# Four graph-attention layers: the head projections and the row maxima of the first two chunks in one stage

## What was changed

The head projections and the maxima of the first two chunks become one stage. The operands of the first batch's heads and the additive mask are loaded during it, and 33 units (32 blocks of two heads, and one transposition for the shift) are spread over the quarters of batches 2 to 7. Normalized nodes overwrite x, and hT, hi, lo and v are kept in two quarters of 512 nodes each; stores go out by quarters. Half of the copies of v go to ScalarE. In the first stage the last batch has an rstd and a normalized tile of its own, the last two mask tiles are kept after the factors, and GpSimd multiplies the last batch but one by gamma. gat_attention loads the first half of the row ahead of the nodes.

```diff
             def root_h(b):
-                pool.wait_ge(h1_ready, b)
-                norm_root(nc, pool, tmp_h, minus_half[:], rstd_h[:], chain_h, (b + 1) * CHAIN_H, rooted_h)
+                if not last(b):
+                    pool.wait_ge(h1_ready, b)
+                norm_root(nc, pool, tmp_h, minus_half[:], rstd(b), chain_h, (b + 1) * CHAIN_H, rooted_h)
...
+            pool.wait_ge(weights_in, 16 * 7)
+            pool.wait_ge(gamma_done, B - 2)
+            pool.wait_ge(h1_ready, B - 1)
+            nc.gpsimd.tensor_tensor(h1[:], h1[:], gamma[:].unsqueeze(1).to_broadcast([P, T, F]), ALU.mult).then_inc(gamma_done, 1)
...
             def affine(b):
-                dve.wait_ge(h1_ready, b + 1)
-                nc.vector.tensor_tensor(h1[:], h1[:], gamma[:].unsqueeze(1).to_broadcast([P, T, F]), ALU.mult).then_inc(gamma_done, 1)
+                hs = scaled(b)
+                if not (isinstance(b, int) and b == B - 2):
+                    dve.wait_ge(h1_ready, b + 1)
+                    nc.vector.tensor_tensor(hs[:], hs[:], gamma[:].unsqueeze(1).to_broadcast([P, T, F]), ALU.mult).then_inc(gamma_done, 1)
                 dve.wait_ge(gamma_done, b + 1)
                 dve.wait_ge(h_stored, 16 * b)
-                nc.vector.tensor_tensor(h[:, :, 0:F], h1[:], beta[:].unsqueeze(1).to_broadcast([P, T, F]), ALU.add).then_inc(h_ready, 1)
+                nc.vector.tensor_tensor(h[:, :, 0:F], hs[:], beta[:].unsqueeze(1).to_broadcast([P, T, F]), ALU.add).then_inc(h_ready, 1)
...
             def norm_h(b, k):
                 act.wait_ge(rooted_h, b + 1)
-                act.wait_ge(h_ready, b)
+                if not last(b):
+                    act.wait_ge(h_ready, b)
                 for t in range(T):
-                    ins = nc.scalar.activation(h1[:, t, :], h0[k][:, t, 0:F], ACT.Copy, scale=rstd_h[:, t:t + 1])
+                    ins = nc.scalar.activation(scaled(b)[:, t, :], h0[k][:, t, 0:F], ACT.Copy, scale=rstd(b)[:, t:t + 1])
...
                 if last(b):
                     norm_h(b - 1, 1 - k)
-                    keep_mask(b, 0)
                 else:
...
             fs.scalar(nc, act, keep)
-            keep_mask(B - 1, 1)
+            for a in range(2):
+                keep_mask(B - 1, a)
...
             def load(b, k):
-                sp.dma_start(h[:, k], io["h_nodes"][bass.ds(b, 1)].rearrange("one p t f -> p (one t) f")).then_inc(h_loaded[k], 16)
-                for half in range(2):
-                    cols = slice(half * HALF, (half + 1) * HALF)
-                    sp.dma_start(row[:, k, cols], io["u_rows"][bass.ds(b, 1), cols].partition_broadcast(P)).then_inc(row_loaded[k][half], 16)
-                sp.dma_start(flat(x[:, k]), node_tiles(x_in, b)).then_inc(x_loaded[k], 16)
+                load_row(b, k, 0)
+                load_h(b, k)
+                load_row(b, k, 1)
+                load_x(b, k)
...
+class HeadState:
...
+    def place_shift(self, sp, io, chunk, u, c):
+        half = T // CH
+        sp.wait_ge(self.shift_ready, chunk + 1)
+        sp.dma_start(io["shifts"][:], self.mshift[:]).then_inc(self.shift_stored, 16)
+        sp.wait_ge(self.shift_stored, 16 * (chunk + 1))
+        for a in range(2):
+            sp.dma_start(self.qs[u][a][3 * HD:3 * HD + 1, c * BANK:(c + 1) * BANK],
+                         io["shifts"][a * half:(a + 1) * half, :].rearrange("(o t) p -> o (t p)", o=1)).then_inc(self.shift_placed, 16)
...
 def nodes1(nc, io, keep):
+    with ExitStack() as stack:
+        hs = HeadState(Scope(nc, stack, "a1"))
+        nodes1_and_first_maxima(nc, io, keep, hs)
+        heads(nc, io, keep, hs)
...
+def nodes1_and_first_maxima(nc, io, keep, hs):
+    RT = T // CH
+    UNITS = RT * CH
+    TURN = UNITS // 4
+    FIRST = 2
+    units = [(0, n) for n in range(UNITS)] + [(1, n) for n in (*range(TURN), -1, *range(TURN, UNITS))]
+    quarters = CH * (B - FIRST)
+    def due(b, q):
+        j = CH * (b - FIRST) + q
+        return range(j * len(units) // quarters, (j + 1) * len(units) // quarters) if b >= FIRST else range(0)
...
+        hT = s.sb("hT", [P, 2, BANK])
+        hi, lo = s.sb("hi", [P, 2, 2, BANK], F16), s.sb("lo", [P, 2, 2, BANK], F16)
+        v = s.sb("v", [P, 2, 2, 4, 2, HD + 1])
+        qk_ps = s.ps("qk_ps", [P, 3, BANK])
+        v_ps = s.ps("v_ps", [P, BANK])
+        mx_ps = s.ps("mx_ps", [P, 2, BANK])
...
+            def load(b):
+                sp.dma_start(flat(x[b % 2][:]), node_tiles(io["x1"], b)).then_inc(x_loaded[b % 2], 16)
+            def store(b, q):
+                n, k, cols = CH * b + q, q % 2, slice(q * BANK, (q + 1) * BANK)
+                sp.wait_ge(hi_done, 2 * (n + 1))
+                sp.wait_ge(lo_done, 2 * (n + 1))
+                for part, names in ((hi, ("q_hi", "k_hi")), (lo, ("q_lo", "k_lo"))):
+                    for a, m in enumerate(names):
+                        sp.dma_start(io[m][b:b + 1, :, cols].rearrange("one p n -> p (one n)"), part[:, k, a, :]).then_inc(stored[k], 16)
+                sp.wait_ge(v_kept[k], n // 2 + 1)
+                sp.dma_start(io["v"][b:b + 1].rearrange("one g p (q n) -> p (one g) q n", q=CH)[:, :, q],
+                             v[:, k].rearrange("p g t a d -> p g (t a d)")).then_inc(stored[k], 16)
+            def load_mbias(t):
+                sp.dma_start(hs.mbias[:, t, :], io["mask_bias"][t * P:(t + 1) * P, :]).then_inc(
+                    hs.mbias_early if t < 2 * RT else hs.mbias_loaded, 16)
+            load(0)
+            for buf, m in ((wqk[0], "L1_gnn_W_q"), (wqk[1], "L1_gnn_W_k"), (wv, "L1_gnn_W_v")):
+                sp.dma_start(buf[:], io[m][:]).then_inc(weights_in, 16)
+            load(1)
+            for t in range(2 * RT):
+                load_mbias(t)
+            for b in range(B):
+                for q in range(CH):
+                    if q == 0 and 1 <= b < B - 1:
+                        sp.wait_ge(turned, CH * b)
+                        load(b + 1)
+                    store(b, q)
+                    if b >= 2 and q % 2 == 1 and (b - 2) * 2 + q // 2 < T - 2 * RT:
+                        load_mbias(2 * RT + (b - 2) * 2 + q // 2)
+                    if b == 1 and q == 0:
+                        for k in range(2):
+                            sp.wait_ge(stored[k], 16 * PARTS * 2)
+                        hs.load(sp, io, 0, 0)
+                        hs.load_v(sp, io, 0, 0)
+                    if b == 2 and q == 0:
+                        hs.load(sp, io, 0, 1)
+                        hs.load_v(sp, io, 0, 1)
+            hs.place_shift(sp, io, 0, 0, 0)
...
+            def split(b, q):
+                n, k = CH * b + q, q % 2
                 for a in range(2):
+                    c = 2 * n + a
+                    dve.wait_ge(hi_done, c + 1)
+                    nc.vector.tensor_tensor(lo[:, k, a, :], qk_ps[:, c % 3, :], hi[:, k, a, :], ALU.subtract).then_inc(lo_done, 1)
+                if k == 1:
+                    dve.wait_ge(v_done, n + 1)
+                    for g in range(2):
+                        ins = nc.vector.tensor_copy(v[:, k, g, :, :, 0:HD],
+                                                    v_ps[:].rearrange("p (t g a d) -> p g t a d", g=2, a=2, d=HD)[:, g])
+                    ins.then_inc(v_kept[1], 1)
+            def take(i):
+                chunk, n = units[i]
+                dve.wait_ge(mx_scored, i + 1)
+                if n < 0:
+                    nc.vector.tensor_scalar(hs.mshift[:], mx_ps[0:2 * RT, 0, 0:P], -1.0 / SHIFT_UNIT, None,
+                                            ALU.mult).then_inc(hs.shift_ready, 1)
+                    dve.wait_ge(hs.shift_ready, 1)
+                    dve.sem_inc(mx_taken, 1)
+                    return
+                if i == 0:
+                    dve.wait_ge(hs.mbias_early, 16 * 2 * RT)
+                t, kc = RT * chunk + n // CH, n % CH
+                for a in range(2):
+                    last = nc.vector.tensor_tensor_reduce(out=mx_ps[:, a, :], in0=mx_ps[:, a, :],
+                                                          in1=hs.mbias[:, t, kc * BANK:(kc + 1) * BANK], scale=1.0, scalar=-3.0e38,
+                                                          op0=ALU.add, op1=ALU.max,
+                                                          accum_out=hs.mx[:, chunk, a * RT + n // CH, kc:kc + 1])
+                last.then_inc(mx_taken, 1)
+                if n == UNITS - 1:
+                    dve.wait_ge(mx_taken, i + 1)
+                    nc.vector.tensor_reduce(hs.mrow[:], hs.mx[:, chunk], AX.X, ALU.max).then_inc(hs.rows_done, 1)
+            dve.wait_ge(consts_ready, 2)
+            stats(0)
+            shifts(0)
+            for b in range(B):
+                if b + 1 < B:
+                    stats(b + 1)
+                for q in range(CH):
+                    if CH * b + q >= 2:
+                        dve.wait_ge(stored[q % 2], 16 * PARTS * ((CH * b + q) // 2))
+                    split(b, q)
+                    if q == 0 and b + 1 < B:
```

(98 more changed lines are left out.)

## What the kernel has to compute

```python
# x: (8, 2048, 128); adj: (2048, 2048); each layer: x = x + gnn(relu(layernorm(x)), adj)
# layer 0: one-head attention with a layer norm inside
h = layernorm((x * node_weights + node_bias + x) @ W) * gamma + beta
e = leaky_relu((h @ a1)[:, :, None] + (h @ a2)[:, None, :], 0.2)
out0 = elu(softmax(where(adj > 0, e, -9e15)) @ h + h)
# layer 1: four heads of 32
q, k, v = x @ W_q, x @ W_k, x @ W_v
scores = where(adj == 0, -inf, q @ k^T / sqrt(32))
out1 = concat_heads(softmax(scores) @ v) @ W_o + b_o
# layer 2: mean over the neighbours; layer 3: one-head attention as in layer 0, without its norm
```

## Baseline

| what | value |
|---|---|
| median of three runs | 3738.05 us |
| profiled execution, its own time | 3732.08 us |
| its span | 3730.3 us |
| busy, TensorE matmul | 3448.8 us (92%) |
| busy, VectorE | 3115.5 us (84%) |
| busy, ScalarE | 1724.5 us (46%) |
| busy, GpSimd | 1773.3 us (48%) |
| granted TensorE clock, mean | 0.959 of full speed |

### One profiled run, no edit

The page is one execution under the profiler, slowest core; times in us unless marked ns, Lnnn a source line. Parts: engine busy times, 40 slices in busy tenths (PEclk is TensorE's granted clock), DMA queues, the critical chain, the costliest instruction groups (busy, mean ns, idle before and its releaser), DMA issues. The chain is left out here.

```text
span 3730.3 us, 60307 instructions
## 1 busy us (share of the span) xinstructions
PE 3448.8 (92%) x21132; PEld 1823.1 (49%) x21147; DVE 3115.5 (84%) x7053; ACT 1724.5 (46%) x3546; POOL 1773.3 (48%) x828
## 2 busy tenths in 40 slices
PE   5669999684999999999999999999997999699999
PEld 4669999551111111111111111111115899699999
DVE  6868888667999999999999999999965776477777
ACT  7821111371666666666666666666662444300100
POOL 2400000111888888888888888888891111000000
PEclk8779999895999999999999999999998999899999
DMA  6522121264011100111001110011003332211220
GB/s 231 202 98 85 54 86 52 99 248 172 5 28 28 28 24 11 28 28 28 22 13 28 28 28 7 26 30 28 5 5 104 107 115 81 119 48 56 88 82 28
DMA packets 59727, 240.72 MB, mean 65 GB/s; under 512 B 11696, under 2 KB 14128, under 8 KB 45232
## 3 DMA queue, kind: packets, MB, share of 16 engines
q1 hardware_dynamic: 59440, 236.91, 18.4%
HBM read 151.80 MB, written 85.07 MB: 63 GB/s over the span
## 5 line engine op out<-in xcount | busy, mean ns | idle before, releaser
L1342 POOL TENSOR_TENSOR a_w<-a_w,keep_mask_t 128x1024 f32<-128x1024 f32 x768 | 1631.9, 2151 | 350.0 <-ACT a_w L1327 349.9
L1327 ACT ACTIVATE a_w<-a_sc_ps 128x512 f32<-128x512 f32 x2048 | 1111.4, 595 | 778.1 <-PE a_sc_ps L1244 776.5
L1276 DVE CUSTOM_DVE_ANT_0 a_mx_ps<-a_mx_ps,a_mbias 128x512 f32<-128x512 f32 x2056 | 1352.5, 719 | 81.0 <-PE a_mx_ps L1201 69.2
L1217 PE MATMUL a_o_ps<-a_w,a_v 128*33 128x512 f32 x4096 | 1079.0, 605 | 7.1 <-POOL a_w L1342 6.9
L844 PE MATMUL g_acc<-g_hv,g_w 128*128 128x129 f32 x8192 | 925.1, 276 | 39.7 <-DVE g_w L780 39.7
L844 PEld LDWEIGHTS g_acc<-g_hv,g_w 128*128 128x128 f32 x8192 | 923.4, 193 | 41.5 <-DVE g_w L780 41.3
L780 DVE SCALAR_TENSOR_TENSOR g_w<-g_row,keep_s,keep_mask_t 128x1024 f32<-128x1024 f32 x512 | 647.1, 1282 | 203.0 <-PE g_acc L844 181.2
L1244 PE MATMUL a_sc_ps<-a_qs,a_ks 97*128 97x512 f16 x2048 | 621.8, 385 | 0.3
L1201 PEld LDWEIGHTS a_mx_ps<-a_ks,a_qs 32*128 32x128 f16 x2056 | 92.2, 91 | 848.0 <-DVE a_mx L1276 450.6
L1289 DVE TENSOR_TENSOR a_w<-a_w,keep_mask_t 128x1024 f32<-128x1024 f32 x256 | 461.4, 1802 | 28.5 <-ACT a_w L1327 28.5
L1201 PE MATMUL a_mx_ps<-a_ks,a_qs 32*128 32x512 f16 x2056 | 395.7, 392 | 51.6 <-DVE a_mx L1276 32.5
(11 more groups left out here) (223 smaller groups left out, 2155.4 us busy)
## 6 DMA issues: line engine op xcount, KB each, us to landing
h_nodes<-p_h SPq DMA_DIRECT2D x16, 1032.0 KB, 4.2
g_h<-h_nodes SPq DMA_DIRECT2D x16, 1032.0 KB, 6.4
p_adj_in<-in_adj SPq DMA_DIRECT2D x16, 1024.0 KB, 8.6
g_row<-u_rows SPq DMA_DIRECT2D x32, 512.0 KB, 7.3
p_x<-x SPq DMA_DIRECT2D x16, 1024.0 KB, 8.7
v<-p_v SPq DMA_DIRECT2D x8, 1056.0 KB, 6.9
a_v<-v SPq DMA_DIRECT2D x16, 528.0 KB, 3.6
p_x<-in_x SPq DMA_DIRECT2D x8, 1024.0 KB, 4.8
```

What stands on the lines that cost most here:

```text
L1217: mm = nc.tensor.matmul(o_ps[2 * HD * a:2 * HD * a + HD + 1, c % 2, :], v[u][:, jt, a, :], w[:, g % PB, a, :], start=(jt == 0), stop=(jt = ...
L1276: last = nc.vector.tensor_tensor_reduce(out=mx_ps[:, buf, a, :], in0=mx_ps[:, buf, a, :], in1=mbias[:, t, kc * BANK:(kc + 1) * BANK], scal ...
L1327: nc.scalar.activation(w[:, g % PB, a], sc_ps[:, n % SB], ACT.Exp, scale=SCALE).then_inc(exp_done, 1)
L1342: nc.gpsimd.tensor_tensor(w[:, g % PB], w[:, g % PB], keep["mask_t"][:, jt, c * BANK:(c + 1) * BANK].unsqueeze(1).to_broadcast([P, 2, BANK ...
```

## Expected

Three waits were taken to bound the kernel where the change acts. Gap 62 less 38 given back is 24, plus 8 for the tail and 2 for rows: 34 us less than 3738, so 3704 us, 3686 to 3722 in 8 of 10 cases.

## Timing with the edit

Run time went up by 0.62%.

The changed kernel takes 3758.55 us (median of four runs, 3757.64 to 3761.20), the kernel before, over the same comparison, 3736.80 us. The ratio is 1.0062 with a 95% interval of 1.0050 to 1.0075: slower by 0.6%, where a gain of 34 us had been forecast. The two profiled executions lie 27.1 us apart, the medians 21.8 us, as the profiled one before took 3732.08 us, less than any of its four timed runs.

The account below looks back on a forecast made before the run.

Parts of the forecast that it names:

- The gap between projections and heads: Between the last projection cast and the first attention exponential: only about 11 of 73 us stay, 62 us removed.
- The tail of the first stage: At the first stage's end, the last root's and last norm's waits both go; 8 of 12 us counted as gain.
- The row loaded before the nodes: In the two single-head attentions, loading the row before the nodes gains 2 us.
- The stretch of the projections: In the projection batches, added maxima, store waits and queued loads cost 4 to 6 us a batch, 38 us.
- The strongest way to the other side: Quarters run in series with their maxima and stores; six batches take 30 us instead of 17, time 3750 us; slower 0.04.

## Review

### Why the prediction was wrong

The forecast was 34 us less than before; the kernel became 21.8 us slower (3758.6 against 3736.8 us). The main cause is the late load of x. The change lets the normalized nodes overwrite x, so the next batch's x can be loaded only once the old one is transposed, and SyncE issues that load behind the stores of the batch's last quarter. VectorE then waits about 7 us at the head of each of six batches, 41.0 us in all, with the first low halves, and so the products, behind it in program order. With the normalized nodes in a tile of their own and loads two batches ahead, and the rest as changed but for two mask tiles that are loaded later, the kernel took 3720.2 us instead of 3758.6, and the projections 42.4 us less. With nodes still overwritten and only the load issued one quarter earlier it took 3728.3 us, so most of the loss lies in where the load stands among SyncE's stores. That overwriting alone would cost anything is not shown. Even with the load out of the way the gain is 14.9 us (3720.2 against 3735.1 us before, timed together), not 34.

Step by step:

- *The gap between projections and heads, 62 us to be removed by taking loads, memsets and maxima out of it.* Right: 64.7 us went (73.9 to 9.2 us).
- *The tail of the first stage, 8 us from two waits that go.* Both waits went, but the size was a little high: TensorE starts the first attention 8.3 us earlier in the profiled execution, of which 1.8 us were there before the tail began. The tail itself gave 6.6 us, and 5.7 to 6.6 us is what four other kernels with the same first stage show.
- *The row loaded before the nodes, 2 us over two attentions.* Wrong: from the first load's issue to TensorE's start the first attention takes 8.5 us (203.55 to 212.09), before 8.3 (212.10 to 220.42), and the second 8.9 (3276.09 to 3284.94), before 8.5 (3247.01 to 3255.54). VectorE starts sooner, but the nodes land later, and TensorE now waits for ScalarE's scaled nodes.
- *The stretch of the projections, 38 us more for maxima, quarter stores and queued loads.* This step failed: from the second batch's statistics to the last cast it took 234.3 us instead of 134.5, which is 99.8 us more. The sum had no term for the load of x. The two kernels showed it: the old load waited for "normed", the new one for "turned" of the batch and stood behind its stores. VectorE's idle time in a batch was taken for room in part, while the change made a new wait. The 38 us were not well founded either: 4 to 6 us over six to eight batches is 24 to 48 us, 35 in the middle.
- The strongest way to the other side, batches of 30 us and a time of 3750 us, came near: batches took 29.5 to 34.4 us. But slower had a chance of only 4 in 100, and the reason given was the chain of maxima and stores, not the load, so the nearness is in part luck. Its own figures give 3744 us: six batches at 13 us more are 78, against gains of 62, 8 and 2.

How the 99.8 us divide, by taking one thing away after the other: 42.4 us are the late load (234.3 to 191.9 us). 26.0 us more are the maxima among the quarters (191.9 to 165.9 us with the maxima behind the stage as well); with the load left late they are 31.4 us, and the late load with the maxima away is 37.0 us (202.9 to 165.9). So the late load is the largest part in either order. The last 31.4 us (165.9 against 134.5 us) lie with the quarters and the operand loads. 19.1 of them fall in the two batches in which operands are loaded (25.8 and 26.9 us instead of 16.8), where ScalarE waits 15.9 us for stores issued around these loads. The other 12.3 us are spread over the rest, where a batch takes 19.0 us. Loading the operands elsewhere was not tried, so that they cause the waits is argued and not shown. The two last parts together, 57 us, are also more than the 38 that had been counted for them.

The Trainium skill, page "Trainium Kernel Development and Optimization", section "Best Practices", asks to double-buffer, so that transfers overlap the work. The trace before agrees, and the one after shows what else it needs: x has two buffers in both kernels, but the waits for it, beyond the first, are 0 before and 41.0 us after, as a buffer falls free later and its load is issued later still.

### What to carry to other kernels

When a result is to overwrite its input, look at when the next load into that buffer can start, where it stands in the queue that issues it, and what stands behind its consumer in program order; two buffers hide a load only if it is issued early enough. Here the waits were 41.0 us with the load behind the last quarter's stores, and 12.2 us with it one quarter earlier in the same buffers. Idle time of an engine in a chain is room only if what is put there leaves the chain's own releases as early as they were. Loads that free an engine belong ahead of stores that nobody waits for yet.

### What the runs showed of the hardware that had not been expected

A tiny operation of VectorE lasted until GpSimd's multiplication by gamma in the first stage's tail was over. The timeline of both engines after the change:

```profile
183.51 4.51 POOL L385 TENSOR_TENSOR p_h<-p_h,p_gamma 128x2048 f32<-128x2048 f32 x1 [0.39 <-ACT p_h L556]
...
184.91 3.13 DVE L146 TENSOR_SCALAR p_x<-keep_ident,p_x 16x16 f32<-16x16 f32 x1
```

The 16x16 multiplication took 0.22 us in the kernel before and 3.13 us here, and it ends at 188.04, when GpSimd's operation ends (188.02). Four further kernels with the same first stage show the same 3.13 us. The Trainium skill, page "SBUF — State Buffer", section "Who interferes with whom", says that VectorE and GpSimd share a port pair as an exclusive lock, which a tensor_scalar can need in its two-port modes; the trace fits that, but no run took the GpSimd operation away to show it.

TensorE also ran slower behind a wait for x. The second product of a quarter, in two halves, after the change, first with TensorE busy just before and then behind the late load:

```profile
847.85 1.02 PE L1174 MATMUL p_qk_ps<-p_hT,p_wk 128*128 128x512 f32 x2
...
863.95 2.08 PE L1174 MATMUL p_qk_ps<-p_hT,p_wk 128*128 128x512 f32 x2 [4.47 <-DVE p_lo L1060]
```

The granted clock was 1.00 of full speed from 846.89 to 850 us, the higher level of 2.4 GHz, and 0.50 from 863.95 to 866.03 us, the lower level of 1.2 GHz, after TensorE had waited 4.47 us for the low halves behind the statistics. So this wait is paid again in part. Over the whole stretch of the projections the granted clock was 0.78 instead of 0.90, but it was only 0.82 with the normalized nodes in a tile of their own and early loads, and 0.83 with the maxima moved behind the stage as well. Most of the drop is thus there without the waits for x, and its cause was not taken apart.
